# A recommender tower: empty instructions between gathers, later transposes, last layers by batch halves

**Profile.** One profiled execution on the slowest core, in us unless ns is written; L12 is line 12 of the kernel. 1 busy time (PEld: TensorE's weight loads), 2 busy tenths in 40 slices (PEclk: granted clock), 3 DMA queues, 4 the chain that ended last, 5 costly groups with the idle time before them and its releaser, 6 DMA issues.

```text
span 203.4 us, 3185 instructions
## 1 busy us (share of the span) xinstructions
PE 186.7 (92%) x1284; PEld 60.2 (30%) x1284; DVE 142.3 (70%) x132; ACT 41.8 (21%) x55; POOL 134.7 (66%) x202
## 2 busy tenths in 40 slices
PE   6999979979999999999089999999989996999895
PEld 3434533322223222232032223322322221222340
DVE  4499999946989898996404489899883339764500
ACT  4887940030002001101011120101111121111413
POOL 8899999988888989898989898985012220423000
PEclk9999999999999999999958999999999999999999
DMA  5999940000000000000000000010000000000000
GB/s 147 272 281 414 389 125 16 10 13 13 11 13 14 15 10 13 14 13 10 12 12 11 16 11 14 10 16 12 0 2 3 0 0 0 0 5 0 0 0 0
DMA packets 6681, 9.75 MB, mean 48 GB/s; under 512 B 1973, under 2 KB 4469, under 8 KB 6666
## 3 DMA queue, kind: packets, MB, share of 16 engines
q1 hardware_dynamic: 3722, 8.03, 12.3%
q0 software_dynamic: 2944, 1.51, 4.6%
HBM read 9.53 MB, written 0.00 MB: 47 GB/s over the span
## 4 chain that ended last, share of the span: by engine, by line
PE 47%; POOL 42%; issue 5%; DMA 2%; ACT 1%; DVE 1%; DVEq 0%
POOL gathered L386 32%; PE ps L581 16%; PE ps L594 14%; POOL pause L393 10%; PE ps L605 10%; PE ps L618 3%; PE ps L613 2%; PE ps L559 1%; DMA gathered<-tbl,ids_sb 1%; DMA ids_sb<-ids 1%; PE ps L624 1%; DVE prod L492 1%; ACT eT L432 1%; ACT z_sb L435 0%; ACT prod L457 0%
## 5 line engine op out<-in xcount | busy, mean ns | idle before, releaser
L492 DVE TENSOR_TENSOR prod<-ps,eT 128x1024 f32<-128x1024 f32 (+2 forms) x91 | 109.8, 1264 | 40.6 <-PE ps L581 32.1
L386 POOL DMA_INDIRECT gathered<-tbl,ids_sb x92 | 93.0, 1010 | 15.3 <-issue 15.0
L581 PE MATMUL ps<-eT,w_sb 32*128 32x512 f32 (+2 forms) x380 | 69.5, 639 | 3.5 <-DVE prod L492 1.9
L594 PE MATMUL ps<-prod,sel 128*32 128x512 f32 x380 | 52.1, 610 | 0.0
L581 PEld LDWEIGHTS ps<-eT,w_sb 32*128 32x128 f32 (+2 forms) x380 | 21.9, 183 | 50.4 <-issue 32.7
L400 POOL TENSOR_TENSOR tabs<-tabs 128x512 f32<-128x512 f32 x8 | 10.1, 1266 | 36.6 <-ACT tabs L449 36.6
L477 DVE TENSOR_SCALAR hot<-ids_half,row_of 125x2048 bf16<-125x2048 f16 x34 | 28.1, 893 | 4.1 <-ACT ids_half L414 4.1
L393 POOL MEMSET pause<- 128x256 f32 x91 | 29.9, 328 | 0.1
L605 PE MATMUL ps<-z_sb,w_sb 128*128 128x512 f32 x40 | 22.1, 669 | 1.4 <-ACT eT L432 1.4
L548 PE MATMUL ps<-hot,lower 125*32 125x512 bf16 x272 | 21.6, 394 | 0.0
L594 PEld LDWEIGHTS ps<-prod,sel 128*32 128x32 f32 x380 | 8.0, 108 | 35.1 <-issue 20.7
(11 more groups left out here) (33 smaller groups left out, 51.5 us busy)
## 6 DMA issues: line engine op xcount, KB each, us to landing
w_sb<-w SPq DMA_DIRECT2D x1, 1536.0 KB
gathered<-tbl,ids_sb POOLq DMA_INDIRECT x92, 2.4
tabs<-hot SPq DMA_DIRECT2D x3, 448.0 KB
w_sb<-wst SPq DMA_DIRECT2D x1, 640.0 KB, 13.0
w_sb<-wst SPq DMA_DIRECT2D x1, 576.0 KB
tabs<-hot SPq DMA_DIRECT2D x1, 560.0 KB
w_sb<-wst SPq DMA_DIRECT2D x1, 512.0 KB, 10.5
w_sb<-w SPq DMA_DIRECT2D x1, 512.0 KB
```

The costliest lines, as they stand in the source:

```text
L386: pool.indirect_dma_start(gathered[J][:, b, K * r:K * r + K], None, tables[f], bass.IndirectOffsetOnAxis(ap=ids_sb[:, F * b + f:F * b + f ...
L492: dve.tensor_tensor(prod[:, x:x + n, :], ps[:, s:s + n, :], eT[:, I:I + 1, :].broadcast_to([P, n, B]), ALU.mult).then_inc(multiplied, 1)
L581: mm = pe.matmul(ps[:, RUN_BANK[p] + i - first, :], w_sb[rows, w_tile(q), :], eT[rows, J, :], start=True, stop=True)
L594: mm = pe.matmul(z_ps[K * (u % G):K * (u % G) + K, :], sel[:, u // G, :], prod[:, RUN_SLOT[p] + t - FIRST_TILE[p], :], start=(u < G), stop ...
```

**Starting point.**

| what | value |
|---|---|
| time, median of 3 runs | 207.26 us (206.95 to 208.34) |
| the profiled execution, its own time | 205.15 us, span 203.4 us |
| TensorE matmuls busy | 186.7 us, 92% of the span |
| VectorE busy | 142.3 us, 70% |
| GpSimd busy | 134.7 us, 66% (92 gathers of 1010 ns and 91 clears of 328 ns in the mean) |
| the chain that ended last | PE 47%, POOL 42%, issue 5%, DMA 2% |
| granted TensorE clock | 0.9 or more of full speed in all of 40 slices but two, one of 0.5 (from 101.7 us) and one of 0.8 |

**Computes.**

```python
e = jnp.stack([tbl_0[ids[:, 0]], ..., tbl_38[ids[:, 38]]], axis=1)   # 512 x 39 x 32
p, q = e[:, ROW, :], e[:, COL, :]                                      # 741 pairs i < j
z = jnp.einsum('bpc,apc,bpa->bp', p, w, q)                             # 512 x 741
h = jnp.concatenate([z, dense_ctx], axis=1)                            # 512 x 757
h = jnp.maximum(h @ W_top1 + b_top1, 0.0)                              # 512 x 512
h = jnp.maximum(h @ W_top2 + b_top2, 0.0)                              # 512 x 256
y = h @ W_top3                                                         # 512 x 1
```

**Change tried.** Between two gathers GpSimd no longer clears a tile; it runs two empty instructions and waits for the end of each before it goes on. The transposes of the blocks 6, 7 and 8 stand one quad ahead of the block's first quad rather than three. Early parts of the first layer may follow each quad rather than every second one, and may stand beside a transpose. At the end the last block of z is copied by batch halves, the rest of the first layer and the second layer run half by half, and the last product is made by quarters of the batch in four groups of columns of the array, so that its copy and store have four rows of 128.

```diff
@@ -24,6 +24,7 @@
 NDENSE = 16
 H1, H2 = 512, 256
 M1, M2 = H1 // P, H2 // P
+HALVES = [slice(0, B // 2), slice(B // 2, B)]
 
 TABLE_ROWS = [12500, 125000, 1000, 12500, 12500, 125000, 1000, 1250, 125000, 1000, 1250, 125000, 12500,
               125000, 12500, 1000, 1250, 125000, 1000, 12500, 1250, 12500, 1250, 1000, 1000, 1000, 12500,
@@ -96,10 +97,10 @@
 NZ = -(-NTILE // ZTILES)
 ROUNDS = [[0, 1], [2, 3], [4]]
 SEL_LAG = 2
-KEEP_LEAD = 3
-PACE = 2
+KEEP_LEAD = {J: 1 if J in (6, 7, 8) else 3 for J in GATHERED}
+PACE = 1
 Z_LAG = 2
-PAUSE = 256
+PAUSES = 2
 WARM = [2, 2]
 
 
@@ -178,10 +179,9 @@
         steps.append(("quad", q))
         since += 1
         for T in GATHERED[1:]:
-            if q == FIRST_QUAD[T] - KEEP_LEAD:
+            if q == FIRST_QUAD[T] - KEEP_LEAD[T]:
                 steps.append(("keep", T))
-        near = any(0 < FIRST_QUAD[T] - KEEP_LEAD - q <= 1 for T in GATHERED)
-        if early and since >= PACE and not near and all(there(zb) for zb in ROUNDS[early[0][1]]):
+        if early and since >= PACE and all(there(zb) for zb in ROUNDS[early[0][1]]):
             steps.append(("early", *early.pop(0)))
             since = 0
         sums(q - SEL_LAG, False)
@@ -259,21 +259,23 @@
         w1_sb = sb("w1_sb", [P, NZ, H1])
         w2_sb = sb("w2_sb", [P, M1, H2])
         z_sb = sb("z_sb", [P, NZ, B])
-        pause = sb("pause", [P, PAUSE])
         h_early = [tabs[:, M1 * B * i:M1 * B * (i + 1)].rearrange("p (m b) -> p m b", m=M1) for i in range(2)]
 
         h1_sum = [prod[:, m, :] for m in range(M1)]
         h1_sb = [prod[:, M1 + m, :] for m in range(M1)]
         h2_sb = [prod[:, 2 * M1 + m, :] for m in range(M2)]
-        y_sb = prod[0:1, 2 * M1 + M2, :]
+        y_sb = prod[:, 2 * M1 + M2, 0:P]
 
         ps = ctx.enter_context(nc.psum_tensor("ps", [P, 8, B], F32))
         z_ps, side_ps = ps[:, 6, :], ps[:, 7, :]
         look_ps = [[ps[:, bank, :] for bank in banks] for banks in [(0, 1), (2, 3), (0, 1), (6, 7)]]
         ids_ps = [ps[0:HP, bank:bank + G, :] for bank in (0, 4, 4, 4)]
-        h1_ps = [ps[:, bank, :] for bank in (1, 5, 2, 3)]
-        h2_ps = [ps[:, bank, :] for bank in (0, 4)]
-        y_ps = z_ps[0:1, :]
+
+        h1_ps = [[ps[:, bank, of] for bank in banks] for of, banks in zip(HALVES, [(1, 5, 2, 3), (0, 4, 7, 6)])]
+        h2_ps = [[ps[:, bank, of] for bank in banks] for of, banks in zip(HALVES, [(1, 5), (2, 3)])]
+
+        y_ps = [ps[2 * K * i:2 * K * i + K + 1, bank, 0:P] for i, bank in enumerate((0, 4))]
+        y_rows = [y_sb[2 * K * i:2 * K * i + K + 1, :] for i in range(len(HALVES))]
 
         ids_in = sem("ids_in")
         hot_ids_in = sem("hot_ids_in")
@@ -359,8 +361,8 @@
                             p = first % P
                             sp.dma_start(z_sb[p:p + row_step + 1:row_step, step[1], :],
                                          dense_t[2 * i:2 * i + 2, :]).then_inc(dense_in[step[1]], 16)
-            sp.wait_ge(y_kept, 1)
-            sp.dma_start(y.rearrange("b o -> o b"), y_sb).then_inc(y_out, 16)
+            sp.wait_ge(y_kept, len(HALVES))
+            sp.dma_start(y.rearrange("(g b) o -> g (b o)", b=P), y_sb[0:P:K, :]).then_inc(y_out, 16)
             sp.wait_ge(y_out, 16)
 
         @block.gpsimd
@@ -387,11 +389,11 @@
                         gathered[J][:, b, K * r:K * r + K], None, tables[f],
                         bass.IndirectOffsetOnAxis(ap=ids_sb[:, F * b + f:F * b + f + 1], axis=0),
                     ).then_inc(rows_in[J], 16)
-                    if pauses:
-                        pool.wait_ge(paused, pauses)
                     if (J, r, b) != (*fields[-1], NCHUNK - 1):
-                        pool.memset(pause[:, :], 0.0).then_inc(paused, 1)
-                        pauses += 1
+                        for _ in range(PAUSES):
+                            pool.engine_nop().then_inc(paused, 1)
+                            pauses += 1
+                            pool.wait_ge(paused, pauses)
             for i, (m, n) in enumerate(EARLY):
                 if n > 0:
                     pool.wait_ge(early_kept, i + 1)
@@ -432,7 +434,11 @@
                         act.activation(eT[0:n, J, :], side_ps[0:n, :], ACT.Copy).then_inc(eT_made, 1)
                 elif step[0] == "z":
                     act.wait_ge(summed, step[2])
-                    act.activation(z_sb[:, step[1], :], z_ps, ACT.Copy).then_inc(z_kept, 1)
+                    if step[1] < NZ - 1:
+                        act.activation(z_sb[:, step[1], :], z_ps, ACT.Copy).then_inc(z_kept, 1)
+                    else:
+                        for of in HALVES:
+                            act.activation(z_sb[:, step[1], of], z_ps[:, of], ACT.Copy).then_inc(z_kept, 1)
                 elif step[0] == "early":
                     m, n = step[1:]
                     i = EARLY.index((m, n))
@@ -447,14 +453,17 @@
                         if n > 1:
                             act.wait_ge(early_added, i - 2 * M1 + 1)
                         act.activation(h_early[1][:, m, :], side_ps, ACT.Copy).then_inc(early_kept, 1)
-            for m in range(M1):
-                act.wait_ge(h1_added, m + 1)
-                act.activation(h1_sb[m], h1_sum[m], ACT.Relu).then_inc(h1_kept, 1)
-            for m in range(M2):
-                act.wait_ge(h2_made, m + 1)
-                act.activation(h2_sb[m], h2_ps[m], ACT.Relu, bias=b2_sb[:, m:m + 1]).then_inc(h2_kept, 1)
-            act.wait_ge(y_made, 1)
-            act.activation(y_sb, y_ps, ACT.Copy).then_inc(y_kept, 1)
+            for i, of in enumerate(HALVES):
+                for m in range(M1):
+                    act.wait_ge(h1_added, M1 * i + m + 1)
+                    act.activation(h1_sb[m][:, of], h1_sum[m][:, of], ACT.Relu).then_inc(h1_kept, 1)
+            for i, of in enumerate(HALVES):
+                for m in range(M2):
+                    act.wait_ge(h2_made, M2 * i + m + 1)
+                    act.activation(h2_sb[m][:, of], h2_ps[i][m], ACT.Relu, bias=b2_sb[:, m:m + 1]).then_inc(h2_kept, 1)
+            for i, of in enumerate(HALVES):
+                act.wait_ge(y_made, i + 1)
+                act.activation(y_rows[i], y_ps[i], ACT.Copy).then_inc(y_kept, 1)
 
         @block.vector
         def _(dve):
@@ -491,13 +500,15 @@
                         s, x = RUN_BANK[p], RUN_SLOT[p]
                         dve.tensor_tensor(prod[:, x:x + n, :], ps[:, s:s + n, :],
                                           eT[:, I:I + 1, :].broadcast_to([P, n, B]), ALU.mult).then_inc(multiplied, 1)
-            for m in range(M1):
-                dve.wait_ge(h1_made, m + 1)
-                if m == 0:
-                    dve.wait_ge(early_kept, len(EARLY))
-                    dve.wait_ge(early_added, M1 * (len(ROUNDS) - 1))
-                    dve.wait_ge(summed, len(SUMS))
-                dve.tensor_tensor(h1_sum[m], h1_ps[m], h_early[0][:, m, :], ALU.add).then_inc(h1_added, 1)
+            for i, of in enumerate(HALVES):
+                for m in range(M1):
+                    dve.wait_ge(h1_made, M1 * i + m + 1)
+                    if i == 0 and m == 0:
+                        dve.wait_ge(early_kept, len(EARLY))
+                        dve.wait_ge(early_added, M1 * (len(ROUNDS) - 1))
+                        dve.wait_ge(summed, len(SUMS))
+                    dve.tensor_tensor(h1_sum[m][:, of], h1_ps[i][m], h_early[0][:, m, of],
+                                      ALU.add).then_inc(h1_added, 1)
 
         @block.tensor
         def _(pe):
@@ -606,23 +617,34 @@
                                        start=(zb == ROUNDS[n][0]), stop=(zb == ROUNDS[n][-1]))
                     mm.then_inc(early_made, 1)
                     side_used.append((early_kept, EARLY.index((m, n)) + 1))
-            for m in range(M1):
-                if m == 0:
-                    wait_z(pe, NZ - 1)
-                    pe.wait_ge(multiplied, NRUN)
-                pe.matmul(h1_ps[m], w1_sb[:, NZ - 1, P * m:P * m + P], z_sb[:, NZ - 1, :],
-                          start=True, stop=True).then_inc(h1_made, 1)
-            for k in range(M1):
-                pe.wait_ge(h1_kept, k + 1)
-                for m in range(M2):
-                    mm = pe.matmul(h2_ps[m], w2_sb[:, k, P * m:P * m + P], h1_sb[k],
-                                   start=(k == 0), stop=(k == M1 - 1))
-                    if k == M1 - 1:
-                        mm.then_inc(h2_made, 1)
-            for k in range(M2):
-                pe.wait_ge(h2_kept, k + 1)
-                mm = pe.matmul(y_ps, w3_sb[:, k:k + 1], h2_sb[k], start=(k == 0), stop=(k == M2 - 1))
-            mm.then_inc(y_made, 1)
+            for i, of in enumerate(HALVES):
+                for m in range(M1):
+                    if m == 0:
+                        pe.wait_ge(z_kept, NZ + i)
+                    if i == 0 and m == 0:
+                        wait_z(pe, NZ - 1)
+                        pe.wait_ge(multiplied, NRUN)
+                        side_free()
```

(20 more changed lines are left out.)

**Outcome.** Change in run time: -2.9%.

The changed kernel takes 200.19 us in the median (199.91 to 201.14) against 207.1 us for the kernel before (205.09 to 208.34): a ratio of 0.971, 95% interval 0.963 to 0.979. That is 6.9 us. The executions of one kernel come as shorter and longer ones: medians and ranges here are of all of them, while a ratio and its interval are of those within about 1.5% of the shortest, on both sides. The span of the profiled execution went from 203.4 us to 198.2 us, 5.2 us; the one of the kernel before was short for that kernel (205.15 us against its median of 207.1 us).

The account below looks back on a forecast made before the run. TensorE was taken to set the pace behind the gathers: 207.3 us less 7.7 us (stall, copy wait, low clock), plus 1.0 us for bunching, less 1.3 us in the tail, gives 199.3 us; predicted 199.5 us, range 195.5 to 205 us.

Parts of the forecast that it names:

- The stall: At the transposes of gathered block 7, TensorE's wait for the rows goes: 5.0 us off.
- The low clock: Behind block 7's wait, first-layer work at granted clock 0.5 (3.78 us against 1.91 us) speeds up: 2.0 us off.
- The wait for the copy: At block 7's transposes, TensorE's wait for the copy goes: 0.7 us off.
- Bunching the first-layer groups: In the quads, bunched groups let VectorE idle in one stretch and limit in the next: 1.0 us given back.
- The tail: At the end, shorter last copy, shorter second half of the last product and halved copies ahead: 1.3 us off.
- The rival: At the gathers, empty instructions cost 0.35 us or more each, period 1.65 us, time about 210 us; slower given 0.09.
- the prediction's margin: At block 7, 5.5 us over 64 gathers, so a gather period up to about 1.53 us costs nothing.

**Why the prediction was right.**

The prediction was 199.5 us with a range of 195.5 to 205 us; the measured time is 200.19 us. The main cause of the gain is the one that it named: TensorE no longer waits for the rows of gathered block 7, and no longer works at half clock behind that wait. With the empty instructions alone put into the kernel before, the stretch that holds these transposes fell from 32.40 us to 24.55 us, 7.85 us, and the time to 0.972 of the kernel before (0.959 to 0.985), where the whole change brought 0.971. With both the empty instructions and the later transposes taken out of the changed kernel the wait came back, and with it a ratio of 0.990.

**The stall.** The prediction took out the wait of 5.0 us because TensorE would come to block 7 at about 107 us, after the rows. It came at 106.55 us. But the wait would have gone in two other ways as well. In the kernel before, later transposes alone left no wait for a gather, and the empty instructions alone left none either. In the changed kernel, putting the clear back or putting the transposes three quads ahead again left the ratio to the kernel before at 0.963 or 0.957; both together brought back a wait of 2.99 us and a ratio of 0.990 (0.984 to 0.995). The two parts hide the same few microseconds, so their gains do not add.

**The low clock.** The prediction put 2.0 us on it, from one first-layer group that takes 3.78 us behind the stall and 1.91 us later. It is larger: with the order of work unchanged, the stretch lost 7.85 us without a wait of 4.96 us, and 5.97 us between the two kernels that differ by a wait of 2.99 us. So 2.9 and 3.0 us came on top of the wait. The half clock (0.5 of 2.4 GHz, which is 1.2 GHz) also slowed the transposes (1.11 us instead of 0.66 us) and the eight matmuls behind the group (1.63 us instead of 1.06 us). The Trainium skill, page "TensorE: Matmul & The Clock Gate", section "HAM oscillation — how this bites in real kernels", describes this pattern, a wait for a DMA after which the next matmuls start at the low clock; the trace agrees, with 0.5 and 0.8 in the two slices behind the wait and 0.9 or more ahead of it.

**The wait for the copy.** Behind block 7's transposes TensorE waited 0.7 us for ScalarE's copy of them, and the prediction took that off too. The wait did go in the changed kernel, where no first-layer group follows the transposes, but it brought nothing. With the transposes three quads ahead again (and the wait back, 0.69 us) the work from ScalarE's copy of gathered block 3 to its fourth copy of z takes 40.02 + 26.09 + 20.85 = 86.96 us; in the changed kernel it takes 40.37 + 25.33 + 21.19 = 86.89 us. What one stretch saves, the two beside it lose.

**Bunching the first-layer groups.** The prediction gave back 1.0 us, as VectorE would idle in one stretch and be the limit in the next. Between ScalarE's second and sixth copy of z the changed kernel takes 98.73 us and the kernel before with the empty instructions alone 97.45 us, with the same work in another order: 1.3 us, read from one profile of each, and both with a low clock behind a wait for VectorE near the end. In times this was not shown: with the old spacing put back the ratio was 0.953 (0.946 to 0.959), which the others' intervals overlap.

**The tail.** The prediction took off 1.3 us; the profile shows 0.77 us, and all five profiles with the new tail have 14.4 to 14.5 us from the start of the last copy of z on, all three with the old one 15.2 to 15.3 us. The last product with the halved copies ahead of it saved 0.85 us and the halved copy of z at the head 0.16 us, together what was expected. The last copy on the chain fell from 0.59 us to 0.27 us, as expected, but the store of four rows of 128 ends 2.08 us after its issue began where that of one row of 512 took 1.56 us. That was the mis-sized term: the store had no place in the sum.

**The sum.** The prediction took 8.0 us off. In the two profiles, from ScalarE's copy of gathered block 3 on, 5.63 us went: 7.85 us with the stall and its clock and 0.77 us in the tail, less 0.11 us ahead of the second copy of z and 2.88 us that the other work between the second and the sixth copy took longer. Of these 2.88 us, 1.60 us also came with the empty instructions alone, as a low clock near the end. The medians moved further apart, by 6.9 us, as the profiled execution of the kernel before was a short one (205.15 us). So the mechanism was right, but that the forecast lies within 0.7 us of the measured time is in part luck: the price of the low clock was put too low, the gains of the tail and of the copy too high, and the low clock near the end was not in the sum.

**The rival.** The way to the other side was a pause of 0.35 us or more for each empty instruction. Two of them with their waits leave a gap of 0.37 us in all, and the period from gather to gather fell from 1.44 us to 1.31 us, where by the prediction's margin 1.53 us would still have been harmless.

**What stays open.** In the changed kernel the granted clock also falls near the end, behind waits of 0.92 and 1.95 us for VectorE. The kernel before has the 1.95 us wait without a fall in its profile; with the empty instructions alone the same wait was followed by one, for 1.60 us. The fall is not in every execution: with the transposes early again in the changed kernel, the mean granted clock was 1.0 in two of four executions and 0.991 and 0.983 in the others. The kernel before may have it too: its profiled execution has a mean of 0.983, and nine of the 13 measured beside the runs of the changed kernel have 0.967 or less. Where the clock fell in those can't be seen, and whether the change makes a fall near the end likelier was not settled.

**What to carry to other kernels.**

When a stall is found, look for every part of a change that hides it: two parts that each suffice bring the gain once, and the rest of the change then has to stand by itself. Price a wait of TensorE by the wait plus the clock behind it; here a wait of 3.0 us cost 6.0 us and one of 5.0 us cost 7.9 us. Ask of work that is moved what it cost where it stood: here a first-layer group of 1.98 us, taken out of a stretch in which VectorE was busy 91% of the time, made that stretch only 0.56 us shorter.

**What the runs showed of the hardware.**

An empty instruction on GpSimd is cheap: 182 of them took 11 to 32 ns each, and two with their waits leave 0.37 us between two gathers. So nearly all of the gap is not the instruction itself. Here is their line in the kernel after (count, ns min/median/max, first and last start):

```profile
L394 POOLq ENGINE_NOP  x182: 11/22/32, 4.9 to 125.1; - x182
```

The clear was not without effect on VectorE. The comparison that makes the one-hot matrices (bf16, 125x2048) took up to 1121 ns in the kernel before and at most 840 ns in the changed one, with medians of 744 and 747 ns. In all four profiled kernels with the clear the longest took 1121 ns, in the four without it 814 to 931 ns. Here it is before and then after:

```profile
L477 DVE TENSOR_SCALAR hot<-ids_half,row_of x34: 733/744/1121, 8.0 to 40.2; 125x2048 bf16<-125x2048 f16 x34
```

```profile
L486 DVE TENSOR_SCALAR hot<-ids_half,row_of x34: 733/747/840, 8.0 to 40.2; 125x2048 bf16<-125x2048 f16 x34
```

The longest are 377 ns over the median, near the 326 ns of one clear. The mean fell from 893 to 748 ns, and the gathers of that stretch from mostly 1.20 us to mostly 0.96 us. The Trainium skill, page "SBUF — State Buffer", section "SBUF: two separate sides", says that VectorE in its faster modes and GpSimd hold a shared pair of ports for a whole instruction and block each other. These numbers fit it, though no run shows which mode the comparison works in or who held the ports. The end did not move by it: TensorE is busy 22.48 us of the 24 us from 10 to 34 us in both kernels.
